# A fused block of scan, experts and windowed attention: attention products on 32 rows or 32 columns of the array, and registers loaded in pairs

## The chip, the cores and the metric

One core of one Trainium2 chip runs the whole program in one launch. The metric is the device time of an execution, in microseconds (us). Five engines work side by side: TensorE (PE, with its weight loads shown as PEld), VectorE (DVE), ScalarE (ACT), GpSimd (POOL) and SyncE (SP), which issues most DMAs. Each runs its own list of instructions in order and waits on semaphores.

## The reference, cut to what matters

```
x  (8, 256, 256), ctx (8, 256, 256): batch, position, feature
x = x + tanh(g0) * scan(norm(x), ctx, ctx)   # r = 0.9 r + k v over positions; q * r
x = x + tanh(f0) * experts(norm(x))          # 32 experts, 8 a token, 2 shared, silu
x = x + tanh(g1) * attention(norm(x), ctx, ctx)
      # 16 heads of 16; scores kept where |i - j| <= 64; softmax; @ V; @ Wo.T + bo
x = x + tanh(f1) * ffn(norm(x))              # top 1 of 2 experts and a shared one, 1024 wide, relu
```

All of it is fp32; the kernel makes each large product of three in fp16: the high parts, and each high part with the other's low part (one function, `three`, lines 1898 to 1900).

## The kernel before, in words

Stages follow one another: the scan; the routing to experts and the shared experts; the **expert loop** (80 steps of 128 token slots, four to a loop body, 160 to 440 us); **attention**, one batch at a time (about 500 to 873 us); and the **last stage**, the second feed-forward network. Nothing plans the order: each engine's list is written out by hand, and a function of the same name on two engines (attend, query_turn) is the two sides of one step.

*Expert loop.* In tile_body TensorE does for each step q: turn (transpose) the rows of s, tile_down of s-3, tile_gate_up of s-1, turn the hidden rows of s-2. The offsets of the experts' weights come from memory into 12 registers, once a body, by load_offsets. VectorE's tile_step does tile_out, tile_hidden_turned (the copy of the turned hidden rows into act_s, which tile_down of the same step waits for), tile_gated, tile_hidden_lo.

*Attention.* Heads are taken in pairs: step n of attend(b) is query half n//4 in score_rows, group of four heads n//2 in score_columns, and half of the group n%2. Two sorts of scores are computed. score_rows (32-row products) gives the scores with queries on the partitions, from which VectorE's maxima takes each query's maximum. score_columns computes them again with keys on the partitions: two masks of 384 columns, and for each head and each half of the keys three products over all 128 rows (the maximum subtracted by headsel and nmT, then K high and K low times the queries). For that each head's queries stand alone, with zeros in the other rows: set_apart, 4 DMAs a batch, copies them into `alone`. ScalarE takes the exponential of both banks. The probabilities are split into P_hi (ScalarE) and P_lo (VectorE); values multiplies them by V high and low, 34 columns a head, the last of which is the sum. half_context adds the halves, inverts the sums (16 a partition) and scales; turn_context turns the context and project_out multiplies it by Wo. The maxima of a batch are turned by turn_maxima into nmT before its score_columns.

The attend of batch b also prepares the next ones: score_rows and maxima of b+1 step by step; for b+2, the expert rows that GpSimd has gathered (fetch, sixteen indirect DMAs, 4 in each of 4 groups) are added to X by VectorE's add_rows, one group each in steps 0 to 3; query_moments gives mean and variance; GpSimd's inverse_root gives rstd; query_rows the normalized rows; query_turn turns them (step 6), ScalarE and VectorE copy them out (query_turn_hi, query_turn_lo), and project_queries, project_keys and project_values follow behind step 7. GpSimd's list is in this order:

```
for g in range(4): fetch(b + 3, g)
inverse_root(7 + b, ...)
add_bias(b)
keys_lo(b + 2, par)
values_lo(b + 2, par)
```

Each group of fetch(b+3) waits until the adds of that group for b+2 have freed its buffer. TensorE's list behind step 7 is values 4, project_queries, values 5, turn_maxima, project_keys, values 6, project_values, values 7. VectorE's is query_turn_lo, probabilities_lo 6, turn_maxima, probabilities_lo 7, split_queries, half_context(b, 1), split_values; half_context(b, 0) is at the head of step 7. There are eight batches: the first and last are written out, and those between run in a hardware loop where they can. The last stage turns its own normalized rows (rows2, turn with turns[2]) in units 2 to 8 by ROWS_AT, TURN_AT and EVICT_AT; those of batches 0 and 1 are turned in the last batch of attention.

## Time and profile before

| | |
|---|---|
| median of 3 runs | 1097.54 us (1093.04 to 1102.3) |
| profiled execution | 1095.78 us, of which the span is 1094.1 |
| mean granted TensorE clock | 0.882 of full speed |
| TensorE busy | 872.6 us, 80% (weight loads 651.9) |
| VectorE busy | 726.8 us, 66% |
| ScalarE busy | 471.7 us, 43% |
| GpSimd busy | 506.3 us, 46% |

Busy time is a sum over an engine's instructions in one execution and says nothing of who waits for whom; the chain of waits follows the work back from the last instruction. The figure behind L is the line of the program. A matmul's start is recorded and its end modelled, so the time a matmul takes of TensorE is the distance to the next start.

### The profile page before, as it was taken

Reading aid. Unit: us, or ns where it says so; the run is one execution under the profiler, and the core shown is the slowest. Engines: PE = TensorE matmul, PEld = TensorE weight load, DVE = VectorE, ACT = ScalarE, POOL = GpSimd, SP = SyncE. Lnnn points to the kernel's source line nnn. Section 1 sums busy time; section 2 is a strip of 40 time slices with the busy share of each in tenths; the row PEclk is TensorE's granted clock in tenths of the full one; section 3 lists DMA queues with packets and bytes.
Section 4 is the critical chain, followed back from the end, with each engine's and each line's share of the span. In section 5 each row is a group of like instructions: output and inputs, shape, how many; then the busy total and the mean of one; then the engine's idle time right before and its main releaser. Section 6 shows DMA issues by size and latency. Waiting matters only on the chain.

```text
span 1094.1 us, 22297 instructions
## 1 busy us (share of the span) xinstructions
PE 872.6 (80%) x7596; PEld 651.9 (60%) x7597; DVE 726.8 (66%) x1559; ACT 471.7 (43%) x748; POOL 506.3 (46%) x483
## 2 busy tenths in 40 slices
PE   4267376788888888225899979898999899999995
PEld 3224265676667776112576756665776656678884
DVE  6995878655555555657847585766766476857774
ACT  4667734455555554521433334342444523223332
POOL 4858345455675552677536261634121233115631
PEclk9578569999999999755998897897999988999998
DMA  6264324475455567645112020212000001012310
GB/s 252 67 198 138 93 80 122 131 234 158 136 173 166 153 149 125 210 140 166 39 49 64 25 78 10 77 34 62 2 11 11 20 21 59 32 47 83 93 49 20
DMA packets 52400, 103.33 MB, mean 94 GB/s; under 512 B 8624, under 2 KB 31152, under 8 KB 52208
## 3 DMA queue, kind: packets, MB, share of 16 engines
q1 hardware_dynamic: 35920, 57.62, 16.1%
q0 software_dynamic: 16416, 44.85, 15.8%
q8 instruction: 41, 0.67, 0.2%
q14 instruction: 23, 0.19, 0.1%
HBM read 70.72 MB, written 29.62 MB: 92 GB/s over the span
## 4 chain that ended last, share of the span: by engine, by line
PE 51%; DVE 21%; POOL 11%; issue 10%; ACT 4%; DMA 2%; DVEq 0%; SPq 0%; POOLq 0%; ACTq 0%
PE ps L1898 13%; PE ps L1899 12%; PE ps L1900 12%; POOL HT L644 8%; DVE X L1596 3%; DVE act_s L1461 2%; PE ps L2211 2%; PE ps L2208 2%; PE ps L2049 2%; DVE nm L1537 1%; PE ps L2158 1%; PE ps L2155 1%; PE ps L2024 1%; DVE stats L1082 1%; PE ps L2178 1%
## 5 line engine op out<-in xcount | busy, mean ns | idle before, releaser
L631 POOL DMA_INDIRECT HT<-h_rows,decs x160 | 155.9, 974 | 136.2 <-PE ps L2024 74.8
L644 POOL DMA_INDIRECT HT<-y_rows,slot_of x128 | 134.2, 1049 | 73.1 <-issue 36.0
L996 ACT ACTIVATE TM<-ps 128x768 f32<-128x768 f32 x64 | 51.9, 811 | 169.2 <-PE ps L2188 169.1
L1898 PE MATMUL ps<-big,stage 128*128 x320 | 88.4, 276 | 0.3 <-ACT stage L906 0.3
L1899 PE MATMUL ps<-big,stage 128*128 x320 | 88.4, 276 | 0.0
L1537 DVE TENSOR_REDUCE nm<-ps 128x4 f32<-128x768 f32 x64 | 61.0, 953 | 40.9 <-PE ps L2158 40.7
L1900 PE MATMUL ps<-big,stage 128*128 x320 | 87.8, 274 | 0.0
L906 ACT ACTIVATE stage<-ps 128x1024 f16<-128x1024 f16 x80 | 80.8, 1011 | 13.4 <-PE ps L2024 12.7
L1596 DVE SCALAR_TENSOR_TENSOR X<-HT,weight_of,X 128x256 f32 (+1 forms) x128 | 65.5, 512 | 24.7 <-DMA HT<-y_rows,slot_of 15.5
L1461 DVE COPY act_s<-ps 128x512 f16<-128x512 f16 x80 | 33.9, 424 | 67.2 <-PE ps L2049 66.4
L1898 PE MATMUL ps<-big,H_hi 128*128 (+1 forms) x272 | 74.8, 275 | 3.4 <-DVE H_lo L1728 1.9
L1899 PE MATMUL ps<-big,H_hi 128*128 (+1 forms) x272 | 74.7, 275 | 0.0
L1900 PE MATMUL ps<-big,H_lo 128*128 (+1 forms) x272 | 74.7, 275 | 0.0
L656 POOL TENSOR_TENSOR stage<-big,H_lo 128x1024 f16<-128x1024 f32 x8 | 18.0, 2245 | 122.7 <-ACT H_lo L971 122.6
L1898 PE MATMUL ps<-big 128*128 128x256 f16 (+1 forms) x240 | 66.6, 278 | 9.5 <-DVE big L1212 9.5
L2155 PE MATMUL ps<-maskb,identb 128*128 128x384 bf16 x128 | 46.7, 365 | 30.6 <-DVE nm L1537 23.7
L920 ACT ACTIVATE H_hi<-prod 128x256 f16<-128x256 f32 x80 | 33.3, 416 | 78.7 <-DVE prod L1445 78.7
L2184 PE MATMUL ps<-nmT,headsel 128*128 128x192 bf16 x256 | 67.2, 262 | 0.0
L1899 PE MATMUL ps<-big 128*128 128x256 f16 (+1 forms) x240 | 66.5, 277 | 0.0
L1900 PE MATMUL ps<-big 128*128 128x256 f16 (+1 forms) x240 | 66.3, 276 | 0.0
L1577 DVE TENSOR_TENSOR ew_raw<-TM,big 128x768 f16<-128x768 f32 x64 | 62.3, 974 | 5.3 <-ACT big L989 5.0
L1898 PE MATMUL ps<-big,act_s 128*128 x160 | 44.4, 277 | 23.3 <-DVE act_s L1461 23.3
(393 smaller groups left out, 2784.0 us busy)
## 6 DMA issues: line engine op xcount, KB each, us to landing
y_rows<-HT SPq DMA_DIRECT2D x80, 256.0 KB
ew_raw<-in_wexp SPq DMA_DIRECT2D x14, 384.0 KB, 3.5
qa<-in_wexp SPq DMA_DIRECT2D x13, 384.0 KB, 3.4
TM<-in_wrest SPq DMA_DIRECT2D x9, 480.0 KB, 4.1
pc_raw<-in_wexp SPq DMA_DIRECT2D x7, 384.0 KB, 3.6
HT<-h_rows,decs POOLq DMA_INDIRECT x160
ew_raw<-in_wrest SPq DMA_DIRECT2D x5, 480.0 KB, 4.3
TM<-in_ctx SPq DMA_DIRECT2D x4, 512.0 KB, 8.4
```

Source lines behind the costliest of these rows:

```text
L631: nc.gpsimd.indirect_dma_start(out=G[:, s % BODY, 2 * D * j:2 * D * j + 2 * D], out_offset=None, in_=h_rows, in_offset=bass.IndirectOffset ...
L644: nc.gpsimd.indirect_dma_start(out=Z[:, (g // 2) * TOP_K + k, :], out_offset=None, in_=y_rows, in_offset=bass.IndirectOffsetOnAxis(ap=slot ...
L906: nc.scalar.activation(gT[:, q % 2, :], ps16[q % 2], ACT.Copy).then_inc(gt_done, 1)
L1461: nc.vector.tensor_copy(HTt[q % 2], ps16[6 + q % 2][:, 0:4 * P]).then_inc(ht_done, 1)
L1537: nc.vector.tensor_reduce(o, ps[:, a:a + 2, 0:2 * SPAN].rearrange("p a (g q) -> p a g q", g=2), AX.X, ALU.max, negate=True).then_inc(max_d ...
L1577: nc.vector.tensor_tensor(P_lo[:, n % 4, :, :], PT[:, n % 4, :, :], P_hi[:, n % 4, :, :], ALU.subtract)\
L1596: nc.vector.scalar_tensor_tensor(xt, Z[:, (g // 2) * TOP_K + k, :], weight_of[:, t, k], xt, ALU.mult, ALU.add).then_inc(z_added, 1)
L1898: nc.tensor.matmul(o, a_hi, b_hi, start=start, stop=False, **kw)
L1899: nc.tensor.matmul(o, a_hi, b_lo, start=False, stop=False, **kw)
L1900: return nc.tensor.matmul(o, a_lo, b_hi, start=False, stop=stop, **kw)
L2155: nc.tensor.matmul(ps[:, bank, 0:2 * SPAN], identb[:, :], maskb[:, qt, :], start=True, stop=False, skip_group_check=True)
L2184: nc.tensor.matmul(o, headsel[:, at_h, :], nmT[:, kt * WINDOW:kt * WINDOW + SPAN], start=False, stop=False, skip_group_check=True)
```

## The change

- **Scores.** score_columns no longer multiplies over 128 rows but over the 32 rows of the head, as score_rows does; both alternate between two strips of rows. `alone` and set_apart go (as do three clearings), and the maxima come as 32-row pieces (part_maxima, nm_sel).
- **Values.** P_hi, P_lo, V2's low parts and turn_context go. values takes a group of four heads: 16 fp32 products whose outputs are 32 columns of the array each, of V and of ones, so that the context arrives turned (features on the partitions) in bank 6 and the sums in bank 7. half_context takes the reciprocal of 512 columns and one product. Half of the features are blanks, so Wo has twice the rows and project_out four products where it had two.
- **Order.** In TensorE's list project_out goes to step 4, values to steps 3, 5, 7 and the end; in VectorE's, maxima come first in a step, half_context(b, 0) behind maxima 7, half_context(b-1, 1) into step 0 ahead of add_rows, query_rows becomes query_shift there and goes itself to ScalarE. Four more turns of the last stage go into the last two batches.
- **Expert loop.** tile_gate_up goes ahead of tile_down, VectorE's tile_gated to the head of its step, and load_offsets loads two registers in every step.
- headsel shrinks from 2048 to 512 columns, with one clearing and eight selections.

```
+        EARLY_ROWS = {(B - 2, 1): 0, (B - 2, 4): 1, (B - 2, 6): 2, (B - 1, 0): 3, (B - 1, 1): 4, (B - 1, 4): 5}
+        EARLY_TURN = {(B - 2, 3): 0, (B - 2, 5): 1, (B - 2, 7): 2, (B - 1, 1): 3, (B - 1, 2): 4, (B - 1, 5): 5}
+        EARLY_EVICT = {(B - 2, 3): 0, (B - 2, 5): 1, (B - 2, 7): 2, (B - 1, 2): 3, (B - 1, 3): 4, (B - 1, 6): 5}
...
-            def set_apart(b):
-                sp.wait_ge(q_ready, b + 1)
-                since(sp, exp_done, 8 * b)
-                for j in range(4):
-                    sl = slice(32 * j, 32 * j + 32)
-                    sp.dma_start(alone[j][sl, :], qs[sl, :]).then_inc(alone_loaded, 16)
...
+                step.inc(nc.gpsimd.memset(nm_sel, 0.0))
+                step.wait()
+                for row in range(0, P, GRP):
+                    if row % 32 < 2 * GRP:
+                        step.inc(nc.gpsimd.affine_select(out=nm_sel, in_=nm_sel, pattern=[[-1, GRP], [0, P]], base=-row,
+                                                         channel_multiplier=1, compare_op=ALU.not_equal, fill=1.0))
+                        step.wait()
...
+                if b == B - 2:
+                    inverse_root(5 + B, 0, FIRST_TILES)
+                if b == B - 1:
+                    inverse_root(6 + B, FIRST_TILES, FFN_EARLY)
                 add_bias(b)
...
+                if b >= B - 2:
+                    for n in range(3):
+                        rows2_lo(3 * (b - B + 2) + n)
                 if b + 2 < B:
...
+            def context_hi(b, half):
+                act.wait_ge(cx_ready, 2 * b + half + 1)
+                since(act, o_done, b)
+                nc.scalar.activation(cT_hi[:, 2 * half:2 * half + 2, :], cx[half].rearrange("p (g n) -> p g n", g=2),
+                                     ACT.Copy).then_inc(c_hi_done, 1)
+            def query_rows(b):
+                act.wait_ge(shift_ready, b + 3)
+                since(act, turns[1].turned, b)
+                for h in range(2):
+                    c = ds(2 * b + h, 1)
+                    last = nc.scalar.activation(rows_st[:, h, :], one(X[:, c, :]), ACT.Identity, bias=shift[:, c],
+                                                scale=rstd[:, c])
+                last.then_inc(turns[1].rows_ready, 1)
...
+                    since(act, av_done, GRP * b + (n - 4) // 2 + 1)
                     nc.scalar.activation(PT[:, n % 4, :, :], ps[:, 0:2, 0:2 * SPAN], ACT.Exp).then_inc(exp_done, 1)
...
+                    if n == 1 and later(b):
+                        context_hi(b - 1, 1)
+                    if n == 5 and within(b + 2):
+                        query_rows(b + 2)
+                    if n == 7:
+                        context_hi(b, 0)
+                    k = at_step(EARLY_EVICT, b, n)
+                    if k is not None:
+                        rows2_hi(k)
+                        turn_hi(turns[2], k, EARLY_BANK[k])
...
             def tile_step(i, q):
 
                 s = i * BODY + q
+                if later(i) or q >= 1:
+                    tile_gated(s - 1, q - 1)
                 if later(i) or q >= 3:
                     tile_out(s - 3, q - 3, i if q >= 3 else i - 1)
                 if later(i) or q >= 2:
                     tile_hidden_turned(s - 2, q - 2)
                 if later(i) or q >= 1:
-                    tile_gated(s - 1, q - 1)
                     tile_hidden_lo(s - 1, q - 1)
...
+            def values_out(b, par):
                 dve.wait_ge(v_done, b + 1)
...
+                since(dve, av_done, GRP * b - GRP)
+                nc.vector.scalar_tensor_tensor(
+                    V2[par][:, :, 0:DH].rearrange("p (k h) d -> p k h d", k=2),
+                    ps[:, 4, :].rearrange("p (k h d) -> p k h d", k=2, d=DH), 1.0 / WS,
+                    rows[:, R_BV:R_BV + D].rearrange("p (h d) -> p h d", d=DH).unsqueeze(1)
+                    .broadcast_to([P, 2, HEADS, DH]), ALU.mult, ALU.add).then_inc(v_ready, 1)
...
             def half_context(b, half):
...
+                dve.wait_ge(av_done, GRP * b + 2 * half + 2)
+                since(dve, c_hi_done, 2 * b - 1 + half)
+                since(dve, cx_ready, 2 * b + half)
+                step.inc(nc.vector.reciprocal(rB, ps[:, 7, :]))
+                step.wait()
+                nc.vector.tensor_tensor(cx[half], ps[:, 6, :], rB, ALU.mult).then_inc(cx_ready, 1)
+            def part_maxima(b):
+                dve.wait_ge(max_done, 8 * b + 8)
+                since(dve, nm_turned, b)
+                of_part = nm.rearrange("p t (j g) -> p t j g", j=4)
+                step.inc(nc.vector.tensor_copy(nm_parts[:, :, :, 0:GRP], of_part))
+                step.wait()
+                nc.vector.tensor_tensor(nm_parts[:, :, :, GRP:2 * GRP], of_part, nm_parts[:, :, :, 0:GRP],
+                                        ALU.subtract).then_inc(nm_hi_done, 1)
             def turn_maxima(b):
                 dve.wait_ge(nm_turned, b + 1)
...
+                nc.vector.tensor_copy(nmT[:, :], ps[:, 5, 0:2 * P]).then_inc(nm_ready, 1)
...
+            def query_shift(b):
                 dve.wait_ge(rstd_ready, 5 + b)
...
+                w = ds(2 * b, 2)
+                nc.vector.scalar_tensor_tensor(shift[:, w], mean[:, w], -1.0, rstd[:, w], ALU.mult, ALU.mult)\
+                    .then_inc(shift_ready, 1)
...
             def attend(b, par):
                 for n in range(8):
...
+                    if within(b + 1):
+                        maxima(b + 1, n)
+                    if n == 0 and later(b):
+                        half_context(b - 1, 1)
+                    if n == 2 and later(b):
+                        context_lo(b - 1, 1)
+                    if n < 4 and within(b + 2):
+                        add_rows(b + 2, n)
+                    if n == 4 and within(b + 2):
+                        query_moments(b + 2)
+                    if n == 5 and within(b + 2):
+                        query_shift(b + 2)
+                    if n == 5 and later(b):
+                        add_attention(b - 1)
                     if n == 7:
                         half_context(b, 0)
...
+                    if n == 0 and not within(b + 2):
+                        if within(b + 1):
+                            moments(0, FIRST_TILES)
+                        else:
+                            moments(FIRST_TILES, FFN_EARLY)
+                    k = at_step(EARLY_ROWS, b, n)
+                    if k is not None:
+                        dve.wait_ge(rstd_ready, 6 + B if k == 5 else 5 + B)
+                        rows2(k)
+                    k = at_step(EARLY_EVICT, b, n)
+                    if k is not None:
+                        turn_lo(turns[2], k, EARLY_BANK[k])
                 if within(b + 2):
                     query_turn_lo(b + 2, par)
...
+                if within(b + 1):
+                    part_maxima(b + 1)
                 if within(b + 1):
                     turn_maxima(b + 1)
+                context_lo(b, 0)
                 if not later(b):
                     floor_row()
...
                 if within(b + 2):
...
+                    split_queries(b + 2, par)
                 if later(b):
                     batch_stats(b - 1)
...
+                if not within(b + 1):
+                    half_context(b, 1)
                 if within(b + 2):
...
+                    values_out(b + 2, par)
...
+            def load_offsets(q, at):
+                pe.load(offset[2 * q:2 * q + 2], offs[0:1, ds(at, 2)])
+            def offsets(q):
+                return [pe.snap(r, min_val=0, max_val=(E - 1) * EW) for r in offset[2 * q:2 * q + 2]]
             def tile_body(i):
...
                 for q in range(BODY):
                     s = i * BODY + q
                     tile_turn(s, q)
+                    if later(i) or q >= 1:
+                        tile_gate_up(s - 1, (q - 1) % BODY, offsets((q - 1) % BODY))
                     if later(i) or q >= 3:
...
+                        tile_down(s - 3, (q - 3) % BODY, offsets((q - 3) % BODY))
+                    load_offsets((q + 1) % BODY, 2 * BODY * i + 2 * q + EPAD + 2)
                     if later(i) or q >= 2:
                         tile_turn_hidden(s - 2, (q - 2) % BODY)
...
                 for jj in range(2):
...
+                    nc.tensor.matmul(ps[:, 2 + jj, 0:2 * SPAN], identb[:, :], maskb[:, qt, :], start=True,
                                      stop=False, skip_group_check=True)
...
+                for gg in range(2):
+                    for jj in range(2):
+                        sl = slice(32 * (2 * jp + jj), 32 * (2 * jp + jj) + 32)
                         last = nc.tensor.matmul(
...
+                            ps[:, 2 + jj, gg * SPAN:gg * SPAN + SPAN],
+                            by_group(qs[par])[sl, 2 * gp + gg, qt * P:qt * P + P],
                             by_group(kh[par])[sl, 2 * gp + gg, qt * WINDOW:qt * WINDOW + SPAN],
                             start=False, stop=(gg == 1), skip_group_check=True)
...
                 for jj in range(2):
...
+                    nc.tensor.matmul(ps[:, jj, 0:2 * SPAN].rearrange("p (t q) -> p t q", t=2), identb[:, :],
                                      maskb[:, :, 0:SPAN], start=True, stop=False, skip_group_check=True)
...
+                for kt in range(2):
+                    at = slice(kt * WINDOW, kt * WINDOW + SPAN)
+                    keys = slice(kt * P, kt * P + P)
+                    q = by_group(qs[par])[:, g, at]
+                    for k, (a, m) in enumerate(((nm_sel[:, g, :], nmT[:, at]), (by_group(kh[par])[:, g, keys], q),
+                                                (by_group(kl[par])[:, g, keys], q))):
+                        for jj in range(2):
+                            sl = slice(32 * (2 * jp + jj), 32 * (2 * jp + jj) + 32)
+                            last = nc.tensor.matmul(ps[:, jj, kt * SPAN:kt * SPAN + SPAN], a[sl], m[sl], start=False,
+                                                    stop=(k == 2), skip_group_check=True)
...
+            def values(b, par, g):
+                pe.wait_ge(exp_done, 8 * b + 2 * g + 2)
+                if g % 2 == 0:
+                    since(pe, cx_ready, 2 * b + g // 2)
+                for kt in range(2):
+                    at = slice((g % 2) * 2 * P + kt * WINDOW, (g % 2) * 2 * P + kt * WINDOW + SPAN)
+                    for bank in (6, 7):
+                        for j in range(4):
+                            p = PT[:, (2 * g + j // 2) % 4, j % 2, kt * SPAN:kt * SPAN + SPAN]
+                            v = V2[par][:, kt * HEADS + 4 * g + j, :] if bank == 6 else ones32
+                            last = nc.tensor.matmul(ps[32 * j:32 * j + 32, bank, at], v, p,
+                                                    start=(g % 2 == 0 and kt == 0), stop=(g % 2 == 1 and kt == 1),
+                                                    skip_group_check=True)
...
             def project_out(b):
...
+                pe.wait_ge(c_split, 2 * b + 2)
                 if within(b + 2):
                     pe.wait_ge(v_ready, b + 3)
...
                 for qt in range(2):
...
+                    for k in range(GRP):
                         w = slice(A_O + k * D, A_O + k * D + D)
                         c = slice(qt * P, qt * P + P)
                         last = three(ps[:, output_bank(b), qt * D:qt * D + D], cT_hi[:, k, c], cT_lo[:, k, c], wr_hi[:, w],
...
+                                     wr_lo[:, w], k == 0, k == GRP - 1)
...
             def turn_maxima(b):
...
+                pe.wait_ge(nm_hi_done, b + 1)
...
                 for qt in range(2):
...
+                    last = nc.tensor.matmul(ps[:, 5, qt * P:qt * P + P], nm_parts[:, qt, :, :].rearrange("p j r -> p (j r)"),
+                                            identb[:, :], start=True, stop=True, skip_group_check=True)
...
             def attend(b, par):
                 pe.wait_ge(nm_ready, b + 1)
...
+                pe.wait_ge(q_ready, b + 1)
                 pe.wait_ge(k_ready, b + 1)
                 for n in range(8):
                     score_columns(b, par, n)
                     if within(b + 1):
                         score_rows(b + 1, 1 - par, n)
...
+                    if n == 4 and later(b):
                         project_out(b - 1)
                     if n == 3:
                         pe.wait_ge(v_ready, b + 1)
...
+                    if n in (3, 5, 7):
+                        values(b, par, (n - 3) // 2)
+                    k = at_step(EARLY_TURN, b, n)
+                    if k is not None:
+                        since(pe, turns[2].lo_done, k - 1 if k in (4, 5) else k)
+                        t, at = rows_home(k)
+                        turn(turns[2], k, at, EARLY_BANK[k], t)
                     if n == 6 and within(b + 2):
                         query_turn(b + 2)
                     if n == 5 and not later(b):
                         floor_rows()
...
                 if within(b + 2):
                     pe.wait_ge(exp_done, 8 * b + 8)
                     project_queries(b + 2, par)
...
                 if within(b + 1):
                     turn_maxima(b + 1)
                 else:
                     first_hidden()
                 if within(b + 2):
                     project_keys(b + 2)
...
                 if within(b + 2):
                     project_values(b + 2)
...
+                values(b, par, 3)
```

## Rows read from the trace of the kernel before

**Rows 1.** The page, part 4: the chain by engine, over the span.

```profile
PE 51%; DVE 21%; POOL 11%; issue 10%; ACT 4%; DMA 2%; DVEq 0%; SPq 0%; POOLq 0%; ACTq 0%
```

**Rows 2.** One window: length, PE, PEld, DVE, ACT, POOL busy; clock; DMA; GB/s.

```profile
630.00:680.00 50.00, 43.95 (x369) 31.09 (x367) 33.17 (x63) 18.24 (x29) 21.92 (x20) 0.86 0.17 48
```

**Rows 3.** Chain of waits through one pass: start us, length us, what.

```profile
631.77 1.02 POOL HT L644
...
653.03 0.75 POOL rstd L516
...
655.54 1.11 PE ps L1917 x4
...
656.98 0.16 PE ps L2184
...
661.74 0.69 DVE act_s L1620
662.57 0.37 PE ps L1898
...
667.85 0.06 PE ps L2208 x2
...
669.04 0.32 PE ps L2362 x2
...
677.34 0.61 DVE prod L1525
...
681.32 0.50 DVE X L1596
```

**Rows 4.** TensorE in the same pass: start, length, line, output<-inputs, [idle].

```profile
632.41 0.34 PE L2155 MATMUL ps<-maskb,identb 128*128 128x384 bf16 x1 [0.28 <-DVE nm L1537]
632.68 0.33 PE L2158 MATMUL ps<-H_lo,H_hi 32*128 32x192 f16 x2
...
640.07 0.34 PE L2178 MATMUL ps<-maskb,identb 128*128 128x384 bf16 x1
640.24 0.25 PE L2184 MATMUL ps<-nmT,headsel 128*128 128x192 bf16 x1
640.32 0.25 PE L2186 MATMUL ps<-qa,H_lo 128*128 128x192 f16 x1
```

**Rows 5.** TensorE in the scan: fp32 products of 256 columns.

```profile
13.45 0.59 PE L1909 MATMUL ps<-TM,decs 128*128 x2
13.88 0.59 PE L1910 MATMUL ps<-TM,decs 128*128 x2
```

**Rows 6.** Groups by shape: busy us, mean ns | idle before, and its releaser.

```profile
L1537 DVE TENSOR_REDUCE nm<-ps 128x4 f32<-128x768 f32 x64 | 61.0, 953 | 40.9 <-PE ps L2158 40.7
L996 ACT ACTIVATE TM<-ps 128x768 f32<-128x768 f32 x64 | 51.9, 811 | 169.2 <-PE ps L2188 169.1
L1898 PE MATMUL ps<-big,act_s 128*128 x160 | 44.4, 277 | 23.3 <-DVE act_s L1461 23.3
...
L1567 DVE RECIPROCAL rc<-TM 128x16 f32<-128x16 f32 x16 | 4.1, 254 | 0.6
...
L1755 DVE TENSOR_TENSOR TM<-TM 128x16 f32<-128x16 f32 x1 | 0.2, 174 | 0.0
```

**Rows 7.** TensorE in one body of the expert loop.

```profile
340.70 0.27 PE L2049 MATMUL ps<-identh,H_hi 128*128 128x128 f16 x2 [0.56 <-issue]
...
348.18 0.28 PE L1898 MATMUL ps<-big,act_s 128*128 x1 [0.16 <-DVE act_s L1461]
...
353.98 0.27 PE L2049 MATMUL ps<-identh,H_hi 128*128 128x128 f16 x2 [0.57 <-issue]
...
354.90 0.62 PE L2024 MATMUL ps<-identh,HT 128*128 128x128 f16 x8 [0.54 <-issue]
```

**Rows 8.** TensorE in the last stage, at the turn of batch 2's rows.

```profile
904.27 1.12 PE L1917 MATMUL ps<-ident,stage 128*128 128x128 f32 x4 [2.83 <-DVE HT L1191]
```

**Rows 9.** Chain of waits ahead of attention: one selection of head_selector.

```profile
293.14 2.02 POOL headsel L562
```

More of the change, by code:

```diff
@@ L1020, in _ @@
                 piece_hi(n)
+            query_rows(0)
             query_turn_hi(0, 0)
@@ L1558, in half_context @@
             def half_context(b, half):
-                dve.wait_ge(av_done, 8 * b + 4 * half + 4)
-                for qt in range(2):
-                    last = nc.vector.tensor_reduce(
-                        avs[:, qt, :, :], ps[:, 6 + qt, 0:8 * 2 * HV].rearrange("p (h s d) -> p h d s", h=8, s=2),
-                        AX.X, ALU.add)
-                last.then_inc(av_read, 1)
-                dve.wait_ge(av_read, 2 * b + half + 1)
-                step.inc(nc.vector.reciprocal(rc[:, :, :], avs[:, :, :, DH]))
@@ L1605, in query_moments @@
                 moments(2 * b, 2 * b + 2)
-            def query_rows(b):
+            def query_shift(b):
                 dve.wait_ge(rstd_ready, 5 + b)
-                since(dve, turns[1].turned, b)
-                for h in range(2):
-                    c = ds(2 * b + h, 1)
-                    last = nc.vector.tensor_scalar(rows_st[:, h, :], one(X[:, c, :]), mean[:, c], rstd[:, c],
-                                                   ALU.subtract, ALU.mult)
-                last.then_inc(turns[1].rows_ready, 1)
+                w = ds(2 * b, 2)
+                nc.vector.scalar_tensor_tensor(shift[:, w], mean[:, w], -1.0, rstd[:, w], ALU.mult, ALU.mult)\
+                    .then_inc(shift_ready, 1)
             def query_turn_lo(b, par):
@@ L1648, in attend @@
-                    if n in (5, 6) and not within(b + 1):
-                        turn_lo(turns[2], n - 5, 3)
+                    if n == 0 and not within(b + 2):
[7 more added lines that the diff above has]
+                        rows2(k)
@@ L1724, in split @@
                 since(dve, d_done, n - 3)
+                if n == 2:
+                    dve.wait_ge(r2_lo_done, 5)
+                    dve.wait_ge(turns[2].turned, 5)
                 if n < FIRST:
@@ L1859, in _ @@
                 if n == 6:
-                    dve.wait_ge(rstd_ready, 6 + B)
-                for k in range(2, B):
+                    dve.wait_ge(rstd_ready, 7 + B)
+                for k in ROWS_AT:
                     if n == ROWS_AT[k]:
@@ L2011, in _ @@
             down(3)
-            offset = [pe.alloc_register(f"expert{n}") for n in range(3 * BODY)]
+            offset = [pe.alloc_register(f"expert{n}") for n in range(2 * BODY)]
             def tile_turn(s, q):
@@ L2230, in project_out @@
                     pe.wait_ge(x_added, b)
+                if isinstance(b, int) and b == B - 1:
+                    pe.wait_ge(turns[2].lo_done, 6)
                 for qt in range(2):
-                    for k in range(KC):
+                    for k in range(GRP):
                         w = slice(A_O + k * D, A_O + k * D + D)
@@ L2380, in attend @@
                         pe.wait_ge(v_ready, b + 1)
-                    if 3 <= n < 7:
-                        values(b, par, n - 3)
-                    if n in (5, 6) and not within(b + 1):
-                        since(pe, turns[2].lo_done, n - 5)
-                        turn(turns[2], n - 5, 0, 3)
+                    if n in (3, 5, 7):
[5 more added lines that the diff above has]
+                        turn(turns[2], k, at, EARLY_BANK[k], t)
                     if n == 6 and within(b + 2):
@@ L2438, in _ @@
                     hidden(n + 2, at)
-                for k in range(2, B):
+                for k in TURN_AT:
                     if n == TURN_AT[k]:
                         pe.wait_ge(turns[2].lo_done, k)
-                        if k == 2:
-                            pe.wait_ge(c_split, B)
-                        turn(turns[2], k, stage_at(k), 3)
+                        t, at = rows_home(k)
+                        turn(turns[2], k, at, 3, t)
                 if n == LOW_GATES:
```

312 lines of the change are left out of this document (81 added, 231 removed).

## Prediction

> **What bounds the kernel now.** I read the chain of waits of the whole span first: TensorE holds 51% of it, VectorE 21%, GpSimd 11% [rows 1]. A mean over stages says little, so I took the windows and the chain of one pass of the attention loop. In a 50 us window TensorE is busy for 44, at a granted clock of 0.86 [rows 2], which looks like a TensorE limit. The chain says otherwise [rows 3]. It begins with the sixteen gathers of fetch(b+3) on GpSimd, 631.8 to 653.0, back to back; then rstd of batch b+2, queued behind them, ends at 653.8 (call it R); the query rows; the turn at 655.5; its eviction, 661.7 to 662.4; the query projection from 662.6 to 667.9; the keys; at 677.3 the values; and the adds of rows, the first four ending at 681.8, after which the next gathers may start (682.1). So the pass of 50.3 us is 22.0 to R and 28.3 from R to the next gather. Five passes have this form (fetch(3) to fetch(7)); the last three batches have no gathers. TensorE idles 3 us before the turn and runs at half clock for a while: a 192-column product takes 0.16 us there against 0.08 earlier [rows 3, 4]. Work taken off TensorE while the gathers run is worth nothing; what lies between R and the first adds is worth five times itself.
>
> The expert loop is different: four steps take 13.3 us (340.7 to 354.0), nearly all of it TensorE, with 0.16 us of idle before each tile_down [rows 7] (23.3 us over the loop [rows 6]) and, once in four steps, 0.57 us at the register load and 0.54 us at the loop's turn [rows 7]. The last stage is TensorE at work with few gaps, such as 2.8 us at 904 [rows 8].
>
> **The change, by parts.** Everything is summed against the profiled run, 1095.8 us (span 1094.1), which lies 1.7 us under the median of the runs.
>
> *Score products.* Today a pass of score_columns is two masks (384 columns, 0.17 us) and twelve 192-column products at 0.08 [rows 4]: 1.33 us. In score_rows the mask ahead of the 32-row products takes 0.27 us instead of 0.16 [rows 4]: 0.11 us is lost at a switch between whole array and 32 rows, and I count the way back alike. After: two masks, one switch, products alternating between two 32-row strips and two PSUM banks, one switch back. The rows show no two strips at work together; bounds are side by side (score_columns 1.05 us, score_rows 0.71) and one after the other (1.55 and 0.87). The pairs share neither rows of the array nor a bank, so I take them as nearly side by side, 1.1 and 0.75; both ends stay in the range. The Trainium skill, TensorEngine Tiling (Array Packing), Key Properties, has it that tiles work in parallel and that a change of tiling mode drains the engine; the 0.11 us agree with the second, and no run so far shows the first. Only step 7 of each pass lies between R and the projection, and step 0 before the adds: at the clocks of the rows that is 1.4 us less per pass. The other six hide beside the gathers.
>
> *Values.* Today 16 small products a pair of heads (1.2 us: 667.85 to 669.04 [rows 3]), eight pairs a batch. After: four groups of 16 fp32 products of 192 columns. An fp32 product of 256 columns takes 0.43 us in two records [rows 5], so one of 192 takes 0.32. Side by side by fours a group takes 1.3 us, one after another 5.2. A product's second record waits for its first on the same strip, and starts are in order, so I take 0.16 us per product: 2.7 us a group, 5.3 at half clock. Group 2 falls in step 7, where VectorE is later anyway (below); group 3 comes before the next score_columns, in place of the pairs there (1.2 us each, two of them on today's chain around the keys): +0.3 us a pass. Set against it, the split of probabilities on ScalarE and VectorE goes, off the chain in these passes.
>
> *Context.* half_context becomes one reciprocal of 512 columns and one product. A reciprocal of 16 columns takes 253 ns, another operation of 16 columns 174 [rows 6]: 80 ns more for 16, or 5 ns an element over the 1.04 that 512-column rows give (0.69 us [rows 3]). So 512 take 0.15 + 512 x 6.2 ns = 3.35 us. The bounds are 0.77 us (the 80 ns are paid once) and 4.4 (all of 253 less 120 scales). I take 3.35, as reciprocals of this width are nowhere in the trace and an excess that scales is the plainer reading. The Trainium skill, VectorE: DVE Perf Modes, says that Reciprocal iterates with a repeat count of 8; eight 0.96 GHz cycles an element would be 4.4 us by estimate and make the total 12 us more than mine. Where it stands matters more. half_context(b,0) now comes after maxima 7 in VectorE's queue, and ahead of query_turn_lo; context_hi(b,0) comes ahead of query_turn_hi on ScalarE. half_context(b-1,1) comes between maxima 0 and the first adds. Both are on the chain.
>
> *From R to the projection.* Today 8.8 us (653.8 to 662.6). After: shift 0.25, query_rows on ScalarE 1.1, exp 6 behind it 0.9 (811 ns [rows 6]), then score_columns 7 and score_rows 7 at half clock 3.4, maxima 7 with its latency 1.15 (953 ns [rows 6]), reciprocal and product 4.15, context_hi 0.65 (taken like the other evictions of 512 columns, 0.69 [rows 3]), query_turn_hi 0.6, query_turn_lo 0.8, start 0.1: 13.1 us. That is +4.3. From the projection to the next gather today 19.5 us. After: projection 4.2 (between its 2.6 and 5.3), maxima turn 0.3, keys 3.0, values 1.4 and 2.7, score_columns and score_rows 2.1, maxima 1.15, half context 4.15, adds and issue 2.7: 21.8. That is +2.3, and with the first +6.6. The DMAs of set_apart, taken off SP's queue, were not late here. Five passes: **+33 us**.
>
> *Last three batches and the first units of the last stage.* Values +1.3 us a group where TensorE is the limit, about +8. Less: score steps 0.2 us each in batches 6 and 7 (-3), the context turn and four of the turns moved ahead into these batches' gaps, two value pairs and half of the gap at 904 [rows 8] in all -9, project_out with twice the rows +1.3. Together **-3 us**. The moved rows2 add a wait on rstd at step 1 of batch 6; maxima 1 are ahead of it, and score_rows 2 waits behind (1 to 2 us, in the sum).
>
> *Expert loop.* tile_gate_up goes ahead of tile_down, so the copy of the turned hidden (0.42 us) lies under 1.3 us of products: the 0.16 us go, and so does the slow first product behind the wait (0.28 instead of 0.11 us [rows 7]), 0.33 us a step. The register load is now of two values in each step, once for twelve every four steps. If a load costs by the value (0.57/12), the four are 0.4 us a body and free; if it costs by the load, three more of 0.57. With the wait gone TensorE's sequencer can run ahead over the twelve turns and hide some. I take -0.22 us a step net: 80 steps, **-17 us**, between -31 and +8. Nothing else is near: two gathers take 2.5 us of GpSimd.
>
> *Smaller.* head_selector clears and selects 512 columns eight times in place of 2048 columns twice (2.0 us each [rows 9]), and three clearings go: 8.9 us become about 5.6 in a stretch where the chain goes through GpSimd, **-3 us**. The start of attention loses a clearing, the low parts of the values and a wait of SP: **-3 us**. A wider piece of weights: +1.
>
> **The sum.** 33 - 3 - 17 - 3 - 3 + 1 = +8: 1104 us against the profiled run. I forecast **1104 us**.
>
> **The rivals.** (A) *The first three kinds of saving are all there*: loads in the expert loop are free (-31) and the projection runs at full clock (-1.6 x 5): 1082. For it: the row of 0.57 us is one of twelve values. (B) *The reciprocal goes at the pace of a copy*, 2.6 us less, twice a pass on the chain: 5 x 5.2 + 2 = 28 us less: 1076. Against it: the 80 ns. (C) *TensorE, not the gather chain, sets the pass*: then what TensorE sheds counts, 1.8 us of score steps less 8 times, some 7 us a batch: 8 x 7 = 56, with the expert loop 1040. Against it: the row of gathers and 3 us of idle. (D) *The loads of two cost what the load of twelve does*, with no lead to hide them: 17 + 8: 1129. It decides from 0.35 us a load upwards. (E) *The 32-column fp32 products do not overlap*: 5.2 us a group, 2.9 us late at the projection, 2.5 us at group 3, and 2.5 x 4 in each of the last three batches, half of it hidden: 5 x 5.4 + 15 = 42 us more: 1146. That would be the change not doing what it says. The Trainium skill, TensorE: Matmul & The Clock Gate, Part 3, gives 2.38 times for three 32-column strips, which speaks against it; no row here does.
>
> **How the numbers follow.** Forecast 0.37; A 0.12, B 0.15, C 0.09, D 0.14, E 0.13. The likeliest case alone spans 1088 to 1120 (reciprocal and clock: 1.5 us a pass each, and 8 us of the loads). The range reaches from under B to E and leaves C out: 1068 to 1148. A measurement of this kernel can tell about 1% from no change (the three runs spread 0.8%). Under 1086.5: A, B, C: 0.36 less a part of A, 0.33. Over 1108.5: D, E and a third of the forecast's: 0.39. Between: 0.28.
>
> **What would show it.** A reciprocal row of 3.3 us, 16 times; a gather-to-gather period of 56 to 57 us in five passes; TensorE idle for over 5 us before each turn; L1898 in tile_down with no idle before it, and idle "issue" at four places a body; fp32 value products 0.16 us apart per product. A period under 50 us would make me wrong on the chain, products 0.32 us apart on the overlap, and a body of four steps over 13.2 us on the loads.

## The result and the profile after

The changed kernel takes 1093.52 us (median of 20 runs) against 1098.24 before (20 runs): ratio 0.996, 95% interval 0.9943 to 0.9978. It was forecast 0.75% slower and is 0.4% faster. The profiled execution has a span of 1090.5 us against 1094.1, so 3.6 us are to be explained, and they are the rest of large parts. By the first exponential of batches 0 and 5, the last turn of hidden rows in the expert loop and the end of the span:

| stretch | before | after | difference | forecast |
|---|---|---|---|---|
| to the end of the expert loop | 438.6 | 418.8 | -19.8 | -17 - 3 |
| to the first exponential of batch 0 | 90.7 | 83.8 | -6.9 | -3 + 1 |
| to that of batch 5 (five passes) | 246.6 | 264.9 | +18.3 | +33 |
| last three batches and last stage | 318.2 | 322.9 | +4.7 | -3 |

The chain by engine barely moves, which says little, as the forecast had it of means [rows 1]; the reciprocal is now a line of its own with 5%:

```profile
PE 54%; DVE 21%; issue 9%; POOL 9%; ACT 4%; DMA 2%; DVEq 0%; SPq 0%; ACTq 0%; POOLq 0%
PE ps L1894 12%; PE ps L1895 12%; PE ps L1896 12%; POOL HT L632 7%; DVE TM L1558 5%; PE ps L2193 4%; PE ps L2020 3%; DVE X L1583 3%; PE ps L2045 3%; PE ps L2177 2%; PE ps L2145 2%; PE ps L2167 1%; PE ps L1913 1%; DVE big L1190 1%; PE ps L2002 1%
...
L1558 DVE RECIPROCAL TM<-ps 128x512 f32<-128x512 f32 x16 | 53.6, 3348 | 3.8 <-PE ps L2193 3.8
```

The window of one pass, against [rows 2] (same columns):

```profile
610.00:664.00 54.00, 37.01 (x378) 21.35 (x378) 30.93 (x50) 14.35 (x23) 19.75 (x19) 0.75 0.14 40
```

TensorE is busy for 37 us of 54 at a granted clock of 0.75, where it was 44 of 50 at 0.86. By estimate some 10 us of full-clock work a pass have gone (43.95 x 0.86 less 37.01 x 0.75), and the pass is longer: TensorE did not set it. The chain of waits through it, against [rows 3]:

```profile
632.91 0.74 POOL rstd L507
...
633.78 1.13 DVE shift L1598
...
635.66 0.59 ACT H_hi L967
636.29 1.12 PE ps L1913 x4
...
641.22 3.36 DVE TM L1558
644.60 0.70 DVE decs L1560
645.35 2.79 PE ps L2193 x32
648.14 0.33 PE ps L1894
...
656.15 1.44 PE ps L2193 x32
657.59 0.43 PE ps L2167 x2
658.02 0.60 PE ps L2177 x12
658.62 0.43 PE ps L2145 x2
659.05 0.29 PE ps L2150 x4
...
660.23 3.36 DVE TM L1558
...
664.22 0.49 DVE X L1583
```

Both reciprocals stand on it, 3.36 us each. Behind the first there is a group of values that the forecast had put beside it: values 2 waits on cx_ready for the banks that half_context(b, 0) reads, so its 2.79 us (half clock) come after the reciprocal and ahead of the projection. The second group, 1.44 us at full clock, is the surprise in price. The next gather and the next rstd, on GpSimd:

```profile
666.88 1.02 POOL L632 DMA_INDIRECT HT<-y_rows,slot_of  x1 [7.15 <-DVE X L1583]
...
687.20 0.73 POOL L507 TENSOR_TENSOR rstd<-veps,halfs 128x2 f32<-128x2 f32 x1
```

So the pass reads:

| | before | forecast | after |
|---|---|---|---|
| rstd to projection | 8.8 | 13.1 | 14.5 |
| projection to next gather | 19.5 | 21.8 | 18.7 |
| gathers to next rstd | 21.7 | 22.0 | 21.1 |

In the last batches TensorE's list of waits (us in total, times, longest) was short before and is not now. First before, from 776 to 874, then after, from 767 to 875:

```profile
PE ps L2178 <- ACT TM L996: 2.3, 3, 0.9
PE ps L2155 <- DVE nm L1537: 1.1, 1, 1.1
```

```profile
PE ps L2193 <- DVE decs L1560: 10.3, 2, 5.1
PE ps L2145 <- DVE nm L1531: 8.8, 3, 4.6
PE ps L1913 <- DVE stage L1176: 2.9, 1, 2.9
```

and from 875 to the end, where values 2 of the last batch wait (1.8 before):

```profile
PE ps L2193 <- DVE decs L1560: 4.7, 1, 4.7
```

decs is the product behind the reciprocal of half 0, and nm the maxima queued behind that of half 1. In the last stage the wait of [rows 8] is gone, with the four turns moved out. In the expert loop, against [rows 7], the wait for act_s has gone. Of the four loads of a body these lines show two (342.79 and 346.00); the idle time at 340.04 and 352.48 is that of the loop's turn, 0.21 to 0.24 where it was 0.54:

```profile
340.04 0.62 PE L2020 MATMUL ps<-identh,HT 128*128 128x128 f16 x8 [0.21 <-issue]
...
342.79 0.28 PE L2045 MATMUL ps<-identh,H_hi 128*128 128x128 f16 x2 [0.17 <-issue]
...
346.00 0.27 PE L2045 MATMUL ps<-identh,H_hi 128*128 128x128 f16 x2 [0.40 <-issue]
...
352.48 0.62 PE L2020 MATMUL ps<-identh,HT 128*128 128x128 f16 x8 [0.24 <-issue]
```

### The profile page after: what moved, and what is told of

The parts are those of the page before. It is cut to its first block, busy times and chain, and to the rows that moved or that the text cites. A ratio compares the mean times of both kernels' runs of the same rounds, so it can differ in the third digit from the quotient of the medians.

```text
span 1090.5 us, 22437 instructions
## 1 busy us (share of the span) xinstructions
PE 808.2 (74%) x7660; PEld 572.3 (52%) x7661; DVE 699.1 (64%) x1454; ACT 444.1 (41%) x708; POOL 487.7 (45%) x477
## 4 chain that ended last, share of the span: by engine, by line
PE 54%; DVE 21%; issue 9%; POOL 9%; ACT 4%; DMA 2%; DVEq 0%; SPq 0%; ACTq 0%; POOLq 0%
PE ps L1894 12%; PE ps L1895 12%; PE ps L1896 12%; POOL HT L632 7%; DVE TM L1558 5%; PE ps L2193 4%; PE ps L2020 3%; DVE X L1583 3%; PE ps L2045 3%; PE ps L2177 2%; PE ps L2145 2%; PE ps L2167 1%; PE ps L1913 1%; DVE big L1190 1%; PE ps L2002 1%
## 5 line engine op out<-in xcount | busy, mean ns | idle before, releaser
L632 POOL DMA_INDIRECT HT<-y_rows,slot_of x128 | 129.4, 1011 | 90.6 <-issue 35.1
L1437 DVE SCALAR_TENSOR_TENSOR prod<-ps,act_s 128x256 f32<-128x256 f32 x80 | 34.0, 425 | 102.6 <-ACT act_s L894 102.4
L1583 DVE SCALAR_TENSOR_TENSOR X<-HT,weight_of,X 128x256 f32 (+1 forms) x128 | 64.2, 501 | 19.1 <-DMA HT<-y_rows,slot_of 10.3
L2145 PE MATMUL ps<-maskb,identb 128*128 128x384 bf16 x128 | 40.5, 407 | 48.2 <-DVE nm L1531 41.2
L1558 DVE RECIPROCAL TM<-ps 128x512 f32<-128x512 f32 x16 | 53.6, 3348 | 3.8 <-PE ps L2193 3.8
L1040 ACT ACTIVATE act_s<-ps,TM 128x256 f32<-128x256 f32 x72 | 34.1, 474 | 53.1 <-PE ps L1896 51.3
L1459 DVE COPY HT<-ps 128x512 f32<-128x512 f32 x80 | 54.5, 681 | 1.7 <-PE ps L1896 1.7
## 6 DMA issues: line engine op xcount, KB each, us to landing
y_rows<-HT SPq DMA_DIRECT2D x80, 256.0 KB, 2.3
```

The source lines that it names most:

```text
L632: nc.gpsimd.indirect_dma_start(out=Z[:, (g // 2) * TOP_K + k, :], out_offset=None, in_=y_rows, in_offset=bass.IndirectOffsetOnAxis(ap=slot ...
L1459: nc.vector.tensor_copy(Y[:, q % BODY, :], ps[:, 4 + q % 2, :]).then_inc(y_done, 1)
L1558: step.inc(nc.vector.reciprocal(rB, ps[:, 7, :]))
L1583: nc.vector.scalar_tensor_tensor(xt, Z[:, (g // 2) * TOP_K + k, :], weight_of[:, t, k], xt, ALU.mult, ALU.add).then_inc(z_added, 1)
L2145: nc.tensor.matmul(ps[:, 2 + jj, 0:2 * SPAN], identb[:, :], maskb[:, qt, :], start=True, stop=False, skip_group_check=True)
```

## The experiments

All ratios are against the kernel before, run on the same chip beside them.

**The expert loop alone, whole and in halves.** Three kernels built on the one before. m_both takes the loop's part of the change; the other two one half each:

```
m_order: tile_gate_up ahead of tile_down, tile_gated first; pe.load of 12 registers once a body
m_pairs: old order;  load_offsets((q + 1) % BODY, 2 * BODY * i + 2 * q + EPAD + 2) in each step
```

> The kernel before with the expert loop's part of the change alone (tile_gate_up ahead of tile_down, tile_gated first, and two registers loaded in every step). Theory (the two stages add up; the loop gives what the trace of the changed kernel shows, 438.7 - 418.9 = 19.8 us): 1078 against 1098, ratio 0.982. Rival (what the loop gains is given back later, since attention waits for loads or gathers that do not move): 1090 or more. In the trace the last turn of hidden rows at 419 us.

> The kernel before with only the new order in the expert loop; the twelve registers are loaded once a body as before. Theory (the order is what gives, the pair loads only cost less in a lump): the wait for act_s and the slow product behind it go, 0.33 us a step or 26 us, with the load's stall of 0.57 us a body left as it is: 1072 to 1076. Rival (the pair loads carry a good part of the gain): 1085 or more.

> The kernel before with only the pair loads in the expert loop, in the old order of steps. If a load costs by the value (0.05 us each), nothing changes: 1098. If it costs by the load (0.2 us and more for each of four), a body is 0.3 to 0.6 us longer and the kernel 6 to 12 us slower, less what hides under the wait for act_s: 1098 to 1106. If the lump of 0.57 us was the dear thing: 1090.

Measured: m_both 1079.59 us, 0.9853 (0.9829 to 0.9877); m_order 1076.15, 0.9839 (0.9801 to 0.9877); m_pairs 1106.72, 1.0116 (1.0083 to 1.0148). From the first turn of hidden rows to the last, the loop takes 273.0 us before, 256.0 in m_both, 249.6 in m_order, 285.4 in m_pairs. So the order gives 23.5 us, and the pair loads cost 12.4 without it and 6.4 with it. (One trace each; the changed kernel and those built on it with the same loop take 253.4 to 255.8.) Here are TensorE's stops in one body of m_order and in m_pairs:

```profile
349.00 0.62 PE L2025 MATMUL ps<-identh,HT 128*128 128x128 f16 x8 [0.54 <-issue]
...
359.22 0.27 PE L1901 MATMUL ps<-big,act_s 128*128 x1
360.10 0.27 PE L2050 MATMUL ps<-identh,H_hi 128*128 128x128 f16 x2 [0.61 <-issue]
...
361.02 0.62 PE L2025 MATMUL ps<-identh,HT 128*128 128x128 f16 x8 [0.54 <-issue]
```

```profile
348.75 0.27 PE L1900 MATMUL ps<-big,stage 128*128 x1
349.25 0.28 PE L2049 MATMUL ps<-identh,H_hi 128*128 128x128 f16 x2 [0.24 <-issue]
...
350.34 0.28 PE L1898 MATMUL ps<-big,act_s 128*128 x1 [0.25 <-DVE act_s L1461]
...
352.82 0.27 PE L2049 MATMUL ps<-identh,H_hi 128*128 128x128 f16 x2 [0.24 <-issue]
...
360.34 0.62 PE L2024 MATMUL ps<-identh,HT 128*128 128x128 f16 x8 [0.21 <-issue]
```

The idle time in brackets is counted from a modelled end, so the price of a load is the distance between the starts around it, less the 0.11 us from one product to the next. For a load of twelve that is 0.77 us (359.22 to 360.10), for one of two 0.39 (348.75 to 349.25); in a body of m_both, with the new order, the four loads of two take 0.30 to 0.56, 0.38 on average. By estimate this is 0.30 a load and 0.04 a value. Four loads of two are then 0.75 us a body dearer than one of twelve, and the loop's turn (the jump back to its head) gives 0.33 of it back (0.54 idle with the load of twelve, 0.21 with pairs); the body takes 12.42 us in m_both and 12.02 in m_order. m_both against m_order is within the intervals as a whole kernel; the loop's own length tells them apart.

**The reciprocal's price on the chain.** `nc.vector.reciprocal(rB, ps[:, 7, :])` becomes `nc.vector.tensor_copy(rB, ps[:, 7, :])`; the softmax is left undivided.

> The changed kernel with the reciprocal of 512 columns replaced by a copy of the same 512 columns (the softmax is left undivided, so its output is another). Theory (16 reciprocals of 3.35 us stand on the chain, two in each pass, and hold up TensorE's third group of values in each batch): a copy takes 0.69 us, so 2.66 us less for each of 15: 40 us, 1054. Rival from the prediction (they count in five passes and once behind them, 28 us): 1066. Rival (TensorE sets the passes and the reciprocals are covered): 1085 to 1094.

Measured: 1050.18 us, 0.9577 (0.9548 to 0.9606), 42 us under the changed kernel's ratio. A gather-to-gather period is 48.1 us in place of 54.2, two reciprocals (2.66 each) and 0.8 more; the five passes take 239.5 us in place of 264.9, and from batch 5 to the end it is 304.8 in place of 322.9. So 18 us of the reciprocals stood where the forecast counted 2. In the same pass of this kernel values 2 still takes its 2.79 us behind the product. Pass 0 is nearly as long as it was (47.3 against 47.9).

**Both halves of the context moved.** half_context(b-1, 1) goes from step 0 to step 1, behind the second adds (a_half1); half_context(b, 0) goes behind part_maxima, and values 2 behind project_keys (a_half0); a_halves has both.

```
 VectorE   n == 1: add_rows(b + 2, 1); half_context(b - 1, 1)
           behind the steps: query_turn_lo; part_maxima; half_context(b, 0); turn_maxima; ...
 TensorE   project_queries; turn_maxima; project_keys; values 2; project_values; values 3
```

> The changed kernel with half_context(b-1, 1) moved from step 0, ahead of the first adds, to step 1 behind the second adds (its split a step later too). Theory (it stands between the projection and the next gathers): the next gathers start 4.0 us sooner in five passes, and TensorE's 4.6 us wait for the maxima of step 1 goes to step 2: 15 to 20 us faster, 1074 to 1079. Rival (the adds of groups 2 and 3 become the late thing for the gathers, as those follow at 5 us each): half of it, 1084.

> The changed kernel with half_context(b, 0) moved from step 7 to behind query_turn_lo and part_maxima, and the third group of values with it from step 7 to behind project_keys; its split goes to the next batch's steps 0 and 1. Theory: from rstd to the projection the reciprocal and product (4.1 us) and the group of values that waits for them (2.8 at half clock) go, and 1.4 come back behind the keys: 5.5 us in each of five passes, and 5 us of TensorE's wait in two or three last batches: 25 to 40 us faster, 1054 to 1069. Rival (the maxima turned behind the reciprocal become late and hold the next batch's first columns): 10 us, 1084.

> Both moves. Theory (they stand at different places of the same chain and add up): 45 to 55 us faster than the changed kernel, 1038 to 1050, with a period of about 45 us from gather to gather. Rival (with both gone another bound shows, TensorE's own work at half clock, 37 us a pass as it is, or VectorE's 31): 1055 to 1065.

Measured: a_half1 1078.23 us, 0.9852 (0.9818 to 0.9887); a_half0 1069.64, 0.9772 (0.9739 to 0.9806); a_halves 1056.92, 0.9655 (0.9624 to 0.9687). Against the changed kernel's 0.996 these are 12, 21 and 33 us; by the spans of the profiled executions 13, 22 and 39. So the two moves add up as the theory has it, within some 4 us, and both together give less than I expected (45 to 55 us); their total, 1057 us, is one that the rival named. In a_halves GpSimd's first gathers of two passes are 47.6 us apart (45 expected). TensorE is busy for 35.5 of these at a granted clock of 0.82 and VectorE for 31.2, so neither sets the pass, as the rival had it. The chain has one reciprocal left, among the gathers:

```profile
645.90 1.02 POOL L632 DMA_INDIRECT HT<-y_rows,slot_of  x1 [4.68 <-DVE X L1584]
...
693.54 1.03 POOL L632 DMA_INDIRECT HT<-y_rows,slot_of  x1 [4.70 <-DVE X L1584]
```

```profile
648.68 3.36 DVE TM L1559
...
652.68 0.68 DVE qa L1538
653.36 0.87 DVE nm L1532
...
655.40 0.50 DVE X L1584
...
666.80 0.74 POOL rstd L507
```

Rstd to projection takes 8.2 us here (8.8 before the change), projection to gather 17.8 with two groups of values in it, and gathers to rstd 21.6, 0.5 more than in the changed kernel, with the reciprocal among them.

**Do the strips of columns overlap?** Three kernels change only the fp32 products of a group. a_strips swaps the two inner loops, so that two products in a row use the same 32 columns (its expectation says four; the loop over the halves of the keys stayed outside). a_strips4 has all four of a head in a row. a_extra adds products to the first strip:

```
+ if kt == 0 and bank == 7:
+     for more in range(3): nc.tensor.matmul(ps[0:32, 7, at], ones32, p, ...)
```

> The changed kernel with the 16 fp32 products of a group of values issued strip by strip (all four of one head before the next head), so that neighbours use the same 32 columns. Theory (the four strips of columns work side by side, 1.44 us a group at full clock): now one after the other, 16 x 0.32 = 5.1 us a group, and twice that at half clock. Groups 2 and 3 of each batch stand on the chain, 16 x 3.7 us at full clock and more at half: 60 to 110 us slower, 1155 to 1205. Rival (what keeps the groups short is not the overlap of strips but that a product with 32 columns of weights is cheap anyway): 1094 and groups of 1.4 us.

> The changed kernel with all four fp32 products of a head (both halves of the keys, V and ones) ahead of those of the next head, so that four in a row use the same 32 columns; in the run before it was two in a row, and nothing changed. If a product is cheap by itself, or the queue looks four products ahead, nothing changes again: groups of 1.4 us, 1094. If the strips overlap only with near neighbours, a group takes 3 to 5 us and the kernel 1120 or more.

> The changed kernel with twelve more fp32 products of ones in each group of values, all into the first strip of columns, in four places of three (the sums of one head in four are then too large, so its output is another). Theory (one strip takes 0.32 us a product, four work side by side): the first strip has 16 products instead of 4, so a group takes 5.1 us at full clock instead of 1.4, and the kernel 60 us more or beyond. Rival (a product of 32 columns costs 0.09 us by itself, no strips overlap): 28 x 0.09 = 2.5 us a group, 20 us more.

Measured: a_strips 1095.68 us, 1.0001 (0.998 to 1.0022), its span 1091.2 us against 1090.5 (the changed kernel's ratio of 0.996 is of an earlier series of runs, so ratios of different series can be compared to some 0.4%); a_strips4 1138.97, 1.0391 (1.0374 to 1.0409); a_extra 1190.84, 1.0872 (1.0847 to 1.0897). The groups on the chains of a_strips and of a_strips4:

```profile
644.22 2.81 PE ps L2193 x32
...
655.06 1.47 PE ps L2193 x32
```

```profile
654.21 5.64 PE ps L2193 x32
...
666.61 3.46 PE ps L2193 x32
```

In a_extra a group at full clock goes from 651.10 to the mask at 656.42, 5.3 us. This is one stretch of it, nearly all on the first strip; five records (a product has two) start one after the other between 652.42 and 653.24, 0.16 us each and 0.32 a product:

```profile
652.42 0.98 PE L2198 MATMUL ps<-TM,pc_raw 128*32 128x192 f32 x5
653.08 0.35 PE L2193 MATMUL ps<-TM,pc_raw 128*32 128x192 f32 x1
653.24 0.33 PE L2198 MATMUL ps<-TM,pc_raw 128*32 128x192 f32 x1
```

Sixteen products on one strip take about what 16 x 0.32 makes (5.1), and sixteen over four strips take 1.44. A price of 0.09 us a product, whatever its strip, would have made 2.5 us. So products on different strips do work side by side, 3.6 times as fast as in a row, and the order decides: two in a row on a strip cost nothing that shows (1.47), four in a row make a group 2.4 times as long. The products that a_extra adds also write the same outputs, which it doesn't set apart from the strip; in a_strips4 neighbours on a strip write different outputs and still hold each other up. Three in a row were not tried.

**The early turns of the last stage.** The tables and GpSimd's list are put back, so that batches 0 and 1 are turned in the last batch and the other six in units 2 to 8 (`EARLY_TURN = {(B - 1, 5): 0, (B - 1, 6): 1}`).

> The changed kernel with the turned rows of the last stage where they were before the change (batches 0 and 1 in the last batch of attention, the other six in units 2 to 8 of the last stage). Theory (the four turns in the last two batches lie in TensorE's waits for reciprocals and save the last stage the 4.6 us seen between the traces): 3 to 5 us slower, 1097. Rival (they cost the last batches what they save later): 1093.

Measured: 1099.87 us, 1.0033 (1.002 to 1.0046), 8 us over the changed kernel's ratio. Of the 7.4 us between the spans, 1.3 are there at the first exponential (503.97 against 502.65), ahead of all that was edited, and 0.5 come in the five passes. From the first exponential of batch 7 to the end it is 9.0 us longer (246.0 against 236.9), in batch 6 3.4 us shorter (37.3 against 40.7). So the early turns save 9.0 us from batch 7 on, cost 3.4 in batch 6, and give 5.6 net, of 3 to 5 expected.

**A version that beats both.** Both halves moved, and the twelve registers loaded once a body in the new order.

> The changed kernel with both halves of the context moved, as in the last run of the series before, and with the twelve registers of the expert loop loaded once a body, in the new order of steps. Theory (a load costs mostly by the load, 0.24 us for two values and 0.6 for twelve, so four of two cost more than one of twelve): 3 to 8 us faster than with both halves moved alone, 1049 to 1054. Rival (the gain is noise, or lost again ahead of attention): 1057.

Measured: 1052.05 us, 0.9601 (0.9585 to 0.9617): 4% faster than before, 3.6% than the changed kernel, and 6 us under a_halves by the ratios, 5.3 by the spans, of which the loop gives 5.1 (248.4 us for 253.5).

## Why the prediction was wrong

Within its range (1068 to 1148), with the wrong sign: +8.2 us forecast, -3.6 measured between the spans. Three steps failed. The values were priced twice too dear; the five passes were taken as one form, though the first has one reciprocal less; and in the last batches the reciprocals were left off TensorE's path. The first two made the forecast too high (passes -14.7), the third too low (+7.7); the start of attention gave 4.9 more than forecast. The total is within 12 us in part by luck, as these misses stand against each other. By its steps:

- **What bounds it: right.** The chain of gathers, rstd, projection and adds set the passes after the change too; rival C (1040) is refuted by the window at clock 0.75. (Its 1040 is 1096 less 56 and leaves the expert loop's 17 out, though it says that they are in: with them 1023.)
- **Score products: right.** 0.43 + 0.60 = 1.03 us a pass of score_columns and 0.43 + 0.29 = 0.72 of score_rows, against 1.1 and 0.75.
- **Context, the price: right.** 3.35 us forecast for a reciprocal of 512 columns, 3348 ns measured; rival B is refuted. By the rule of the Trainium skill, VectorE: DVE Perf Modes, of a repeat count of 8 my estimate was 4.4 us; the row decides against that estimate (6.2 ns an element over the start of 0.15 us, or 6.0 cycles at 0.96 GHz).
- **Values, the price: the first step that failed.** "I take 0.16 us per product: 2.7 us a group, 5.3 at half clock" was twice too dear: 1.44 and 2.79. I had reasoned that a product's second record keeps the next one waiting; a_strips, a_strips4 and a_extra show that the next strips start meanwhile. This is the term mis-sized: 1.3 us a pass at group 3, and the +8 in the last batches. Taken out of the sum it is worth up to 14 us by estimate, but no run has the values at the forecast's price. The Trainium skill, TensorEngine Tiling (Array Packing), Key Properties, has tiles at work in parallel; the groups of 1.44 us agree. It was the rule to weigh here too, and the forecast had named it only beside the scores.
- **The passes: +33 forecast, +18.3 measured; the second step that failed.** In passes 1 to 4 it is +4.9 each for +6.6, 7 us of the 14.7 missed. In the pass shown (+4.3): +5.7 up to the projection (forecast +4.3; the overlap of values 2 with the reciprocal isn't there, since they wait for it), -0.8 behind it (forecast +2.3; 1.3 of the difference is group 3) and -0.6 at the gathers. Pass 0 is 1.1 us shorter and not longer, the other 7.7. It has no context of a batch before, so one reciprocal only, and a_copy shows that even this one costs it no more than 0.7 us (47.9 against 47.3). I had taken five passes of one form where four are.
- **Last batches and last stage: -3 forecast, +4.7 measured; the third step that failed.** I counted the reciprocals only on the gather chain. Without gathers they stop TensorE, for 15.0 us at values 2 (10.3 and 4.7) and 8.8 at the maxima; a_copy gets 18 us back there. The early turns, with 5.6 us net, hide part of it, and the cheap values may.
- **Expert loop: -17 forecast, -17.0 measured** in m_both, with its parts near enough: the order gives 23.5 us where I took 26 (0.33 us a step), and the pair loads cost 6.4 where I took 9. A load of two costs half of one of twelve (0.38 us for 0.77), more than the 0.35 from which rival D was to decide. It didn't: the loop's turn is shorter with pairs, which D left out.
- **head_selector and the start of attention**: the loop of the changed kernel is 2.5 us shorter than m_both's, for 3 forecast against [rows 9], but a_half1, with the same loop and the same head_selector, is only 0.2 shorter, so this isn't shown. The stretch to the first exponential gives 6.9 for 2; m_both has 1.5 of it with nothing changed there. The kernels built on the changed one have 83.6 to 86.7 us in that stretch, so a single trace has it to 3 us, and which of the removed clearings, splits or waits gives the rest was not tried.
- **Rival E** (1146) has its mechanism refuted by a_extra. Only when four products in a row go to one strip is much of the overlap lost: a_strips4 takes 1139 us.

## What to carry to other kernels

Read a new operation's wait from both sides: the reciprocal was priced right on VectorE and still missed where TensorE waited for the banks that it reads. A slow operation that nobody needs soon goes behind those that feed the chain (33 us here for moving two calls and a group of values). Work taken off TensorE, which didn't set the passes here, did not shorten the pass shown: it was busy 37 us instead of 44, at a granted clock of 0.75 instead of 0.86. Products on different 32-column strips are to be issued in turn, and small register loads in one piece.

## What the runs showed of the hardware

Sixteen fp32 products of 192 columns on four strips of 32 columns take 1.44 us at full clock, on one strip 5.1 to 5.3; two in a row on a strip cost nothing (1.47), four in a row 3.46. A reciprocal of 512 fp32 columns takes 3348 ns where a copy or a product of that width takes 690. A load of two registers in TensorE's list costs it 0.38 us and one of twelve 0.77, from start to start, and the loop's turn is 0.33 us longer with the load of twelve.
